# Another order of the opening and of one stretch per layer in a two-layer transformer kernel

## The diff under test

In the opening, the weight tail is loaded ahead of the second half of x. On TensorE the conditioning row (`ada_row`) comes ahead of the first half's transposes, and the first half's modulation and split come ahead of everything of the second half (statistics, norm). The zeros in q_stack are written by ScalarE (a copy of a broadcast zero), early, and no more by GpSimd. The first two weight tiles' low parts are computed by VectorE and no more by GpSimd, each at its own step; of the tail the high part is copied by ScalarE and the low part computed by VectorE. The gates are broadcast to all partitions by a matmul over all rows of ada_rows with a broadcast column of the identity, in place of one row and a tile of ones, which is gone. In each layer EARLY_AT is 39 and no more 40; the steps up to the norm lie one step earlier beside it, so two in all (the three of `tro` one), and the transposes, modulation, split and MLP products stay at the same absolute step.

```diff
     steps = [("ada_c",), ("ada_load", 0, 0), ...
-             ..., ("w_load", 0, W_QKV1), ("x_load",), ("w_load", 0, W_QKV_TAIL),
+             ..., ("w_load", 0, W_QKV1), ("w_load", 0, W_QKV_TAIL), ("x_load",),
              ("ada_load", 0, 1), ("ada_load", 0, 2), ("b2_load",)]
-    steps += [("stats", 0, 0, 0), ("stats", 0, 0, 1), ("aggr", 0, 0, 0), ("sel_set",), ("ln", 0, 0, 0), ("tr", 0, 0, 0),
-              ("w_split", 0, W_QKV0), ("w_split", 0, W_QKV1), ("w_split", 0, W_QKV_TAIL)]
-    steps += [("stats", 0, 0, 2), ("stats", 0, 0, 3), ("aggr", 0, 0, 1), ("q_zero",), ("ada_row", 0, 0), ("ada_t", 0, 0),
-              ("ln", 0, 0, 1), ("mod", 0, 0, 0), ("split", 0, 0, 0)]
+    steps += [("stats", 0, 0, 0), ("stats", 0, 0, 1), ("aggr", 0, 0, 0), ("q_zero",), ("sel_set",), ("ln", 0, 0, 0)]
+    steps += [("ada_row", 0, 0), ("tr", 0, 0, 0), ("ada_t", 0, 0), ("w_split", 0, W_QKV0), ("mod", 0, 0, 0), ("split", 0, 0, 0),
+              ("w_split", 0, W_QKV1), ("w_split", 0, W_QKV_TAIL)]
+    steps += [("stats", 0, 0, 2), ("stats", 0, 0, 3), ("aggr", 0, 0, 1), ("ln", 0, 0, 1)]
...
     at = [(0, ("tro", layer, 0)), (1, ("tro_hi", layer, 0)), (2, ("tro_lo", layer, 0)),
-          (4, ("proj", layer, 0)), (6, ("proj", layer, 1)), (6, ("x1", layer, 0)), (7, ("stats", 1, layer, 0)),
-          (8, ("x1", layer, 1)), (9, ("stats", 1, layer, 1)), (9, ("aggr", 1, layer, 0)), (11, ("ln", 1, layer, 0)),
-          (13, ("tr", 1, layer, 0)), (14, ("mod", 1, layer, 0)), (16, ("split", 1, layer, 0))]
+          (3, ("proj", layer, 0)), (5, ("proj", layer, 1)), (5, ("x1", layer, 0)), (6, ("stats", 1, layer, 0)),
+          (7, ("x1", layer, 1)), (8, ("stats", 1, layer, 1)), (8, ("aggr", 1, layer, 0)), (10, ("ln", 1, layer, 0)),
+          (14, ("tr", 1, layer, 0)), (15, ("mod", 1, layer, 0)), (17, ("split", 1, layer, 0))]
     for u in range(EARLY_FC1):
-        at += [(18 + 2 * u, ("fc1", layer, 0, u)), (19 + 2 * u, ("fc1_out", layer, 0, u))]
+        at += [(19 + 2 * u, ("fc1", layer, 0, u)), (20 + 2 * u, ("fc1_out", layer, 0, u))]
...
-EARLY_AT = 40
+EARLY_AT = 39
...
-                    mm(ps[:, 0:C], ones[32 * j:32 * j + 1, :], ada_rows[32 * j:32 * j + 1, 0:C], start=True, stop=True).then_inc(done, 1)
+                    mm(ps[:, 0:C], ident[0:n, 32 * j:32 * j + 1].to_broadcast([n, P]), ada_rows[0:n, 0:C], start=True, stop=True).then_inc(done, 1)
...
+                elif kind == "q_zero":
+                    act.wait_ge(qk_ones, 1)
+                    for i in range(2):
+                        rows = slice(SIDE * (1 - i), SIDE * (2 - i))
+                        fn(q_stack[rows, i, :, :].rearrange("p a n -> p (a n)"),
+                           qk_lo[rows, 0, 0, 0:1].bitcast(F32).to_broadcast([SIDE, HP * HALF]), ACT.Copy).then_inc(q_zeroed, 1)
...
+                elif kind == "w_split" and args == (0, W_QKV_TAIL):
+                    act.wait_ge(*chunk_in(*args))
+                    fn(w_qkv[0:KT_TAIL, 4, :], stage(*args)[0:KT_TAIL, 0:3 * C], ACT.Copy).then_inc(w_tail_step, 1)
...
+                elif kind == "w_split" and layer_start(*args):
+                    layer, chunk = args
+                    dve.wait_ge(*chunk_in(layer, chunk))
+                    dve.wait_ge(w_high, chunk + 1)
+                    v.tensor_tensor(w_qkv[:, 2 + chunk, :], stage(layer, chunk)[:, 0:3 * C], w_qkv[:, chunk, :].bitcast(F32),
+                                    ALU.subtract).then_inc(w_low, 1)
                 elif kind == "w_split" and args == (0, W_QKV_TAIL):
-                    split_tail(dve, v, *args)
+                    dve.wait_ge(*chunk_in(*args))
+                    dve.wait_ge(w_tail_step, 1)
+                    stacked = w_qkv[2 * TAIL:3 * TAIL + 1, 4, :]
+                    v.tensor_tensor(stacked, stage(*args)[2 * TAIL:3 * TAIL + 1, 0:3 * C], stacked.bitcast(F32), ALU.subtract).then_inc(w_tail, 1)
...
-                elif kind == "q_zero":
-                    pool.wait_ge(sel_set, 1)
-                    pool.wait_ge(rstd_done[0], 2)
-                    for i in range(2):
-                        g.memset(q_stack[SIDE * (1 - i):SIDE * (2 - i), i, :, :].bitcast(F32), 0.0).then_inc(q_zeroed, 1)
-                        pool.wait_ge(q_zeroed, i + 1)
...
-                elif kind == "w_split" and args[1] not in TAILS:
+                elif kind == "w_split" and args[1] not in TAILS and not layer_start(*args):
...
-                    if layer_start(layer, chunk):
-                        pool.wait_ge(xn_ready[0], 1)
```

More of the change, by code:

```diff
@@ L87, in schedule @@
 def schedule():
-    steps = [("ada_c",), ("ada_load", 0, 0), ("w_load", 0, W_QKV0), ("w_load", 0, W_QKV1), ("x_load",), ("w_load", 0, W_QKV_TAIL),
+    steps = [("ada_c",), ("ada_load", 0, 0), ("w_load", 0, W_QKV0), ("w_load", 0, W_QKV1), ("w_load", 0, W_QKV_TAIL), ("x_load",),
              ("ada_load", 0, 1), ("ada_load", 0, 2), ("b2_load",)]
-    steps += [("stats", 0, 0, 0), ("stats", 0, 0, 1), ("aggr", 0, 0, 0), ("sel_set",), ("ln", 0, 0, 0), ("tr", 0, 0, 0),
-              ("w_split", 0, W_QKV0), ("w_split", 0, W_QKV1), ("w_split", 0, W_QKV_TAIL)]
-    steps += [("stats", 0, 0, 2), ("stats", 0, 0, 3), ("aggr", 0, 0, 1), ("q_zero",), ("ada_row", 0, 0), ("ada_t", 0, 0),
-              ("ln", 0, 0, 1), ("mod", 0, 0, 0), ("split", 0, 0, 0)]
+    steps += [("stats", 0, 0, 0), ("stats", 0, 0, 1), ("aggr", 0, 0, 0), ("q_zero",), ("sel_set",), ("ln", 0, 0, 0)]
+    steps += [("ada_row", 0, 0), ("tr", 0, 0, 0), ("ada_t", 0, 0), ("w_split", 0, W_QKV0), ("mod", 0, 0, 0), ("split", 0, 0, 0),
+              ("w_split", 0, W_QKV1), ("w_split", 0, W_QKV_TAIL)]
+    steps += [("stats", 0, 0, 2), ("stats", 0, 0, 3), ("aggr", 0, 0, 1), ("ln", 0, 0, 1)]
     steps += [("w_load", 0, c) for c in FIRST_LOADS]
@@ L332, in two_layers @@
         ident = sb("ident", (P, P))
-        ones = sb("ones", (P, P))
         probs_flat = probs[:, :, :, :].rearrange("p a h n -> p (a h n)")
@@ L365, in two_layers @@
         qkh_done = sem("qkh_done")
-        ones_set, mx_hi, mx_in = sem("ones_set"), sem("mx_hi"), sems("mx_in", 2 * MX_RING)
+        mx_hi, mx_in = sem("mx_hi"), sems("mx_in", 2 * MX_RING)
         pv_half = sem("pv_half")
@@ L635, in _ @@
                     taken_out(pe, "ada_row", layer, part)
-                    pe.wait_ge(ones_set, 1)
+                    n = 32 * len(ADA_PARTS[layer][part])
                     ps, done = bank_to_fill(pe, *step)
-                    mm(ps[:, 0:C], ones[32 * j:32 * j + 1, :], ada_rows[32 * j:32 * j + 1, 0:C], start=True, stop=True).then_inc(done, 1)
+                    mm(ps[:, 0:C], ident[0:n, 32 * j:32 * j + 1].to_broadcast([n, P]), ada_rows[0:n, 0:C], start=True, stop=True).then_inc(done, 1)
                 elif kind == "ada_t":
@@ L926, in _ @@
             v.memset(csil[:, :, :], 0.0).then_inc(zeroed, 1)
-            v.memset(ones[:, :], 1.0).then_inc(ones_set, 1)
             v.memset(ln_wb[:, :, :], 0.0).then_inc(zeroed, 1)
@@ L1195, in _ @@
                         pool.wait_ge(w_gated, 4 * layer + (W_PROJ, W_FC2_0, W_FC2_1, W_FC2_2).index(chunk) + 1)
-                    if not layer_start(layer, chunk):
-                        g.tensor_copy(high, raw).then_inc(w_high, 1)
+                    g.tensor_copy(high, raw).then_inc(w_high, 1)
                     pool.wait_ge(w_high, main)
```

## What the kernel has to compute

```python
ada = silu(c) @ W_ada + b_ada                       # six vectors of 288
shift_msa, scale_msa, gate_msa, shift_mlp, scale_mlp, gate_mlp = split(ada, 6)
h = layernorm(x) * (1 + scale_msa) + shift_msa
q, k, v = split(h @ W_qkv + b_qkv, 3)               # 16 heads of 18
o = softmax(q @ k.T * 18 ** -0.5) @ v
x = x + gate_msa * (o @ W_proj + b_proj)
h = layernorm(x) * (1 + scale_mlp) + shift_mlp
x = x + gate_mlp * (gelu(h @ W_fc1 + b_fc1) @ W_fc2 + b_fc2)   # hidden size 1152
```

## Where the time went without the edit

| | before |
|---|---|
| median of 3 runs | 310.0 us (309.76 to 311.68) |
| the profiled execution, its own time | 310.6 us |
| its span, slowest core (the cores: 304.6 to 308.8) | 308.8 us |
| TensorE matmul busy | 260.1 us (84%) |
| VectorE busy | 180.9 us (59%) |
| ScalarE busy | 148.2 us (48%) |
| GpSimd busy | 107.1 us (35%) |
| TensorE busy from 10 to 20 us, and from 20 to 26 us | 3.80 and 0.07 us |
| TensorE busy from 67 to 109 us | 41.21 us |

### One profiled run, no edit

The page is one execution under the profiler, slowest core; times in us unless marked ns, Lnnn a source line. Parts: engine busy times, 40 slices in busy tenths (PEclk is TensorE's granted clock), DMA queues, the critical chain, the costliest instruction groups (busy, mean ns, idle before and its releaser), DMA issues.

```text
span 308.8 us, 5582 instructions; the slowest of 8 cores (304.6 to 308.8 us)
## 1 busy us (share of the span) xinstructions
PE 260.1 (84%) x2003; PEld 201.1 (65%) x2003; DVE 180.9 (59%) x387; ACT 148.2 (48%) x292; POOL 107.1 (35%) x91
## 2 busy tenths in 40 slices
PE   0506979799999997897889996789999997988896
PEld 0206865676654675496889985576666764768796
DVE  5184555576755796304764755867777974227441
ACT  1210641267756775547035073158777755661230
POOL 4650002956891940101212000959970002003120
PEclk9955997899999999799999999999999997999999
DMA  5983002024641313000000000045000000000101
GB/s 111 279 195 86 3 0 86 1 81 138 183 146 43 63 39 93 3 1 2 2 0 2 0 0 3 0 136 156 20 4 3 1 1 3 1 2 2 38 0 40
DMA packets 11594, 15.20 MB, mean 49 GB/s; under 512 B 3168, under 2 KB 8772, under 8 KB 11568
## 3 DMA queue, kind: packets, MB, share of 16 engines
q1 hardware_dynamic: 11568, 14.85, 17.7%
HBM read 14.12 MB, written 0.59 MB: 48 GB/s over the span
## 4 chain that ended last, share of the span: by engine, by line
PE 47%; issue 18%; DVE 15%; POOL 7%; ACT 4%; DMA 4%; SPq 3%; DVEq 0%; ACTq 0%; POOLq 0%
PE ps L586 14%; PE ps L710 6%; PE ps L774 5%; PE ps L728 5%; DVE mx L1052 5%; PE ps L692 4%; DMA w_stage<-L_cond_b_qkv 3%; PE ps L629 2%; PE ps L587 2%; POOL w_fc L1199 2%; POOL w_stage L1194 2%; PE ps L671 2%; DVE xn L945 2%; DMA w_stage<-L_cond_fc_w 2%; PE ps L672 1%
## 5 line engine op out<-in xcount | busy, mean ns | idle before, releaser
L1052 DVE TENSOR_REDUCE mx<-ps 128x1 f32<-128x512 f32 x128 | 84.1, 685 | 35.8 <-PE ps L692 35.6
L888 ACT ACTIVATE probs<-ps 128x512 f32<-128x512 f32 x128 | 72.9, 592 | 41.5 <-PE ps L710 39.8
L710 PE MATMUL ps<-q_stack,k_stack 128*128 128x256 f32 x256 | 57.5, 311 | 2.6 <-ACT probs L888 2.0
L692 PE MATMUL ps<-k_stack,q_stack 128*128 128x512 f32 x128 | 51.9, 419 | 1.2 <-DVE k_stack L1039 0.5
L710 PEld LDWEIGHTS ps<-q_stack,k_stack 128*128 128x128 f32 x256 | 40.8, 193 | 18.4 <-ACT probs L888 8.6
L728 PE MATMUL ps<-probs,v_sb 128*32 128x256 f32 x512 | 36.0, 400 | 1.6 <-ACT probs L888 1.6
L586 PE MATMUL ps<-hpost,w_fc 128*128 128x256 f32 x216 | 31.8, 288 | 1.6 <-DVE hpost L1020 1.6
L586 PEld LDWEIGHTS ps<-hpost,w_fc 128*128 128x128 f32 x216 | 28.3, 191 | 4.6 <-issue 2.5
L774 PE MATMUL ps<-w_fc,hid 128*128 128x288 f32 x216 | 30.4, 297 | 0.0
L774 PEld LDWEIGHTS ps<-w_fc,hid 128*128 128x128 f32 x216 | 29.1, 188 | 0.0
L1204 POOL TENSOR_TENSOR rstd<-veps,neghalf 128x2 f32<-128x2 f32 x8 | 5.6, 697 | 64.7 <-DVE veps L997 64.7
(11 more groups left out here) (138 smaller groups left out, 407.7 us busy)
## 6 DMA issues: line engine op xcount, KB each, us to landing
w_stage<-L_cond_W_fc SPq DMA_DIRECT2D x4, 576.0 KB
w_stage<-L_cond_fc_w SPq DMA_DIRECT2D x4, 576.0 KB
uf<-L_cond_ada_w SPq DMA_DIRECT2D x3, 576.0 KB
probs<-L_cond_W_ada SPq DMA_DIRECT2D x2, 576.0 KB
q_stack<-hid SPq DMA_DIRECT2D x64, 2.0 KB
w_stage<-L_cond_W_qkv SPq DMA_DIRECT2D x2, 432.0 KB
residual<-x SPq DMA_DIRECT2D x2, 288.0 KB, 6.8
uf<-L_cond_W_ada SPq DMA_DIRECT2D x1, 576.0 KB
```

The costliest lines, as they stand in the source:

```text
L692: mm(ps[:, :], q_stack[:, i, p, q0:q0 + P], k_stack[:, p, :], start=True, stop=True).then_inc(done, 1)
L710: last = mm(ps[:, HALF * a:HALF * (a + 1)], k_stack[:, p, P * kt:P * (kt + 1)], q_stack[:, i, p, :], start=True, stop=True)
L888: fn(probs[:, n % 2, t % GROUP, :], ps[:, :], ACT.Exp, scale=SCALE).then_inc(free, 1)
L1052: v.tensor_reduce(mx[:, G % MX_RING, qt, 2 * pp + i:2 * pp + i + 1], ps[:, :], AX.X, ALU.max, negate=True).then_inc(free, 1)
```

## Forecast, written ahead of the run

It took TensorE's waits as the bound: 11.10 us idle before the first projection, then TensorE nearly full until 109 us. Sum: 310.0 - 5.4 (opening) - 1.2 (way to the MLP) = 303.4; predicted 303.5 us, range 300.5 to 307.5.

## Measured

The edit saved 2.6% of the run time.

The kernel took 302.65 us after the change (median of 4 runs, 302.54 to 302.93) against 310.84 us for the kernel before beside it (4 runs, 309.76 to 311.76). The ratio is 0.9739, 95% interval 0.9698 to 0.9781: 8.2 us by the medians. Two executions of the runs for experiments 5 and 6, one of experiment 5 (323.8 us) and one of the kernel before (320.5 us), had a low clock on one die and are left out.

A forecast was written before the change was run, and what follows sets the result against it.

The forecast's parts named there:

- The opening: Start of the kernel up to TensorE's first projection: reordering and zeros on ScalarE bring it from 25.9 to 20.5, about 5.4 us.
- the first half's way to the MLP: In both layers: TensorE's waits of 0.69 us for a bank and 0.9 for xn go; up to 2.4 us, counted 1.2.
- the gates: Broadcast of gate vectors: reading all rows at the same column count changes nothing; size zero.
- the forecast's start of its chain: In the opening: TensorE does the same small jobs in another order and is through by about 14.8 us, as before.
- The rival: Opening: TensorE stands on conditioning matmuls, weight products wait for copies, attention closes the gap; stays near 309 (within 1%: 0.15).

The follow-up runs named there:

- experiments 5 and 6: Two runs: the changed kernel with the zeros of q_stack back on GpSimd (ratio 0.9765); the kernel before with only those zeros given to ScalarE (307.44 us).
- experiment 5: The changed kernel with the zeros of q_stack given back to GpSimd, behind the second half's reciprocal deviation: 302.87 to 304.05 us, ratio 0.9765.

## Looking back

### Why the prediction was right, and where its sum was not

Forecast 303.5 us, range 300.5 to 307.5; measured 302.65. The opening, which carries most of the forecast, worked as described. That the total came so close is in part luck: the opening was put 0.8 us too high and the first half's way to the MLP 0.5, the gates, at nothing, gave 2.9, and the forecast started from 310.0 us where the kernel before took 310.84.

**The main cause of the outcome is the opening.** The kernel before with the opening changed alone took 306.04 us against 311.03 (4.6 us by the ratio). The forecast was 5.4. Its mechanism held: VectorE split the first half of the tokens only behind the second half's norm, and that norm was stretched beside GpSimd's zeros. With only the zeros given to ScalarE, in the old order, the first projection came 2.6 us earlier (mean 26.03 to 23.42 us) and the kernel took 307.44 us. With the whole change it started at 21.67 us.

**The term that was mis-sized** is the forecast's start of its chain: TensorE through its small jobs "by about 14.8, as before". It was through at 16.2 us, 1.4 later. With the conditioning matmuls in front, TensorE starts when their weights land (at 11.03 us on the slowest core) and the transposes, which used to run while they were on their way (from 9.5 us), come behind; the twelve conditioning matmuls also took 3.23 us, where they had taken 2.47 on that core. There TensorE, busy with transposes since 9.5 us, had got full clock at 12.4 us; five of the eight cores had that before (2.46 to 3.03 us for the twelve), none after (3.23 or 3.24). From there the forecast's durations held to a few tenths: it gave 0.4 + 1.5 + 1.65 + 2.1 = 5.65 us, and 22.23 - 16.24 = 5.99 were measured. So the projection started at 22.2 instead of 20.5, on that core 3.7 us earlier and not 5.4. On all eight cores it starts 11.2 us behind the first conditioning matmul: the opening now hangs on the landing of those weights, which differs from core to core (9.5 to 11.4 us), and no longer on the second half's work on VectorE. Over all cores the gain is 4.4 us at the projection and 4.1 at the first score tile.

**The step that failed** is the gates, the broadcast of a gate vector to all partitions by two matmuls: the forecast gave "the same column count: nothing" for reading all rows in place of one. With the gates from all rows alone the kernel before fell from 311.03 to 307.87 us; with one-row gates put back alone the changed kernel rose from 302.65 to 305.29. Two things were missed. A one-row gate held TensorE for 0.67 us and an all-row gate of layer 0, 128 rows, holds it for 0.27, which is 0.7 us for the stretch of the first two gates even at full clock (14.0 to 13.3 us). And at the second one-row gate or just behind it the granted clock fell to half on most cores, which cost another 1.5 or 2.8 us. It could have been asked from the profile of before: its windows show 0.50 from 50 to 54 us on the slowest core with TensorE busy all the time, its spans run from 304.6 us at clock 0.994 to 308.8 at 0.956, and the matmul list has the odd shape, one row, just ahead of the fall. Over the eight profiled kernels and 64 cores, half clock in that stretch came on 27 of the 32 cores with one-row gates and on none of the 32 with all-row gates, with the old opening as with the new; what spared the other five isn't shown. A profile that shows cores of equal work with spans 4 us apart holds a term that a chain of waits on one core doesn't show.

**The first half's way to the MLP** was given 1.2 us and is worth about 0.7: with these steps put back alone the changed kernel took 303.38 us, though the intervals of the two ratios overlap. The two waits of 0.69 and 0.90 us did go, but at full clock that earned 0.2 us over both layers together (245.5 to 245.3 us from the first probability tile, s2, to the end on the cores that kept it), since TensorE then waited for ScalarE's exponentials and for a bank. The forecast saw that ("ScalarE and VectorE are close behind") and did not discount enough. The rest of the 0.7 may be clock again: in the profiled execution with the old steps two of eight cores fell to half clock behind the waits for xn, one in each layer, and took 2.0 us longer on that way than the other six. But after the change three cores had half clock at another place and took 1.2 us longer, so this is argued and not shown.

**The rival**, that TensorE would stand on the conditioning matmuls ahead of its transposes, the gain close at another wait and the time stay near 309, came true in its first half alone, at the 1.4 us told above. The gain did not close: what the first score tile had gained was still there at the end, on core 3, which ran at full clock in both kernels: 4.1 us at the first score tile for the row maxima (s1), 4.8 at the first s2, 4.6 at the end.

### What to carry to other kernels

Before costing a chain, look at the granted clock and the spans of all cores: where equal work differs by some per cent, ask what small or odd matmuls stand just ahead of the fall, and try them with all 128 rows if that costs no columns. Two remedies for one wait don't add up: zeros off GpSimd were worth 3.5 us in the old order and 0.8 in the new. When an input's first user is moved to the front, the chain starts at its landing, and what used to fill that time comes behind it.

### What the runs showed of the hardware

TensorE's clock fell while it was recorded busy: 3.71 of the 4 us ahead of the fall, and 4.00 of 4 at 0.50, where the two one-row gates stood, 1.1 us from start to start; with 128 rows in their place and the same 3.71 us it stayed at 1.00. The recorded busy time may hide idle time there: the 3.71 us held 29 recorded matmuls with one row and 34 with 128. The Trainium skill, "TensorE: Matmul & The Clock Gate", section "Part 1: The HAM clock gate", says that the clock goes to half when TensorE has been idle and that activity restores it. That fits the opening, where six projections behind the idle time took 1.59 us and later ones 0.87. By the record it doesn't cover the gates, where there was next to no idle time; here the measurement decides. Whether the few rows themselves count for less, or the 0.4 us more that each gate holds TensorE, no run here tells apart. The gates of layer 1, which stand alone, 11 us apart, were followed by no fall on any core, with one row or with 64.

Such a gate differs more in what follows it than in its own matmuls, whose medians on core 3, at full clock, are 0.453 us before and 0.406 after (two to a gate): from its start to the next matmul's it is 0.67 and 0.27 us. On core 3 before, the weight load of the gate began with its matmul (49.42 and 49.43 us); after, it began 0.23 us ahead (44.99 and 45.22). It is not the one row as such. In layer 1 "all rows" are only 64, and there the all-row gate holds TensorE for 0.68 us, as the one-row gate does. Core 3 before and, below it, after:

```profile
95.14 0.75 PE L638 MATMUL ps<-hf,ones 1*128 1x288 f32 x2
95.82 0.51 PE L710 MATMUL ps<-q_stack,k_stack 128*128 128x256 f32 x2
```

```profile
90.39 0.75 PE L637 MATMUL ps<-hf,ident 64*128 64x288 f32 x2
91.07 0.50 PE L709 MATMUL ps<-q_stack,k_stack 128*128 128x256 f32 x2
```

The 0.27 us came only with 128 rows, the shape of the matmuls around the gate. The Trainium skill, "TensorEngine Tiling (Array Packing)", section "Key Properties", states that a change of the tiling mode drains the engine, which would be such a gap. That 64 rows cost what one row costs agrees with it; no run here shows the drain itself.

The granted clock of the windows was 1.00 in the opening after the change, yet its matmuls ran at half speed (1.48 us for six against 0.87 later, both 128x256). Ahead of a core's first recorded change of clock only the durations tell.

GpSimd's memset of 64x2048 stretched VectorE's tensor_scalar of 128x256 from 0.41 us to 1.69 and 2.03. It was not slowed by a factor: each of the two ended 0.15 us behind the end of the memset beside it (on core 6 before, 22.13 behind 21.98 us and 24.02 behind 23.87), on all 24 cores of the three profiled kernels that had them, so its time looks set by what was left of the memset. The tensor_scalar of 128x96, with a broadcast input, kept its 0.35 us; of its two, one ran beside a memset (from 22.05 us, the second memset from 22.04), the other behind it. The Trainium skill, "GPSIMD Engine Reference", section "1. Specifications", says that GpSimd's SBUF interfaces are shared with VectorE, with contention for VectorE instructions in a 2-port mode or with two SBUF inputs. The traces agree in that one form contends and the other does not; which mode each ran in they don't show.
